# Cross-attention with a routed expert layer: the context also brought in transposed by DMA

### What does this kernel compute?

```python
def attention(q, k, v, Wq, bq, Wk, bk, Wv, bv):          # k = v = ctx_1024 (32, 375, 256)
    qp = einsum('bsd,ed->bse', q, Wq) + bq               # 64 wide
    kp = einsum('bsd,ed->bse', k, Wk) + bk
    vp = einsum('bsd,ed->bse', v, Wv) + bv               # 256 wide
    z = sigmoid(einsum('bqe,bke->bqk', qp, kp) / sqrt(64))
    return einsum('bqk,bkd->bqd', z, vp)

x = x + tanh(g_xattn[0]) * attention(layernorm(x), ctx_1024, ctx_1024, Wq, bq, Wk, bk, Wv, bv)
x = x + tanh(g_ffn[0]) * expert_layer(layernorm(x), ...)
```

### What does the change do?

The host also hands over the context with features on rows (`ctxT_rows`, for each batch 128 rows of 2 x 375 values). A third DMA per batch (384 KB) brings it into `ctxT`, which now has four slots as `ctx_sb` has. The six transposes and the two ScalarE evictions of each batch are left out; the key projection waits for the DMA, and z times context now waits itself for the load of the rows. In the prologue the transposed context of batch 0 is loaded ahead of the weights, its rows behind them.

```diff
--- before.py
+++ after.py
@@ -86,7 +86,7 @@
             self.engine.wait_ge(sem, v)
 
 
-def build(nc, x, ctx_rows, g2, wqT, bq, wkT, bk, wvT, bv, wr, norms, wg, wu, wd, fwg, fwu, fwd, out):
+def build(nc, x, ctx_rows, ctxT_rows, g2, wqT, bq, wkT, bk, wvT, bv, wr, norms, wg, wu, wd, fwg, fwu, fwd, out):
     stack = ExitStack()
     with stack:
         def sb(name, shape, dt=F32):
@@ -133,7 +133,7 @@
         rs1 = sb("rs1", [S, 2, 1])
         y_sb = sb("y_sb", [S, 2, H])
         yT = sb("yT", [128, 2, S])
-        ctxT = sb("ctxT", [128, 2, C])
+        ctxT = sb("ctxT", [128, 4, 2, C])
         kpT = sb("kpT", [QK, C])
         qpT = sb("qpT", [QK, S])
         z_sb = sb("z_sb", [KC, 2, 3, S])
@@ -221,7 +221,6 @@
         yo = sb("yo", [128, 2, H])
 
         bank = [stack.enter_context(nc.psum_tensor(f"bank{i}", [128, 512], F32)) for i in range(8)]
-        ps_c0, ps_c1 = bank[0], bank[1]
         ps_q, ps_k, ps_s, ps_v, ps_o, ps_r = bank[2:8]
 
         r_logit = ps_r[0:S, 0:E]
@@ -231,7 +230,7 @@
         r_tot = ps_s[:, 0:E + 2]
 
         names = ("proj_in const_in c_gp c_dve c_tanh dve_own act_own pool_own "
-                 "st1 rs1_ok y_ok yT_ps c0_ps c1_ps yT_ok c0_ok c1_ok kp_ps qp_ps kp_ok qp_ok s_ps z_ok "
+                 "st1 rs1_ok y_ok yT_ps yT_ok kp_ps qp_ps kp_ok qp_ok s_ps z_ok "
                  "av_ps av_hi av_ok wv_hi wv_ok o_ps x1_ok st2 rs3_ok h_ok base_ok zs_ok inv_ok inv_rd hT_ps hT_ok lg_ps lg_ok "
                  "top_ok ex_ok pos_ps pos_rd cnt2_ok pos2_ps pos2_rd wd_ok lc_ok hlo_ok hot_ok carried tab_ps tab_ok ext_out "
                  "tot_ps plan_ok rows_ok fill_out raw_gu raw_dn gu_hi gu_split wd_hi wd_split gT_ps gT_hi gT_ok wi_ok hw_ok yo_ok yo_free "
@@ -239,6 +238,7 @@
         s = {n: sem(n) for n in names}
         x_in = [sem(f"x_in{i}") for i in range(4)]
         ctx_in = [sem(f"ctx_in{i}") for i in range(4)]
+        ctxT_in = [sem(f"ctxT_in{i}") for i in range(4)]
         h_out = [sem(f"h_out{i}") for i in range(2)]
         base_out = [sem(f"base_out{i}") for i in range(2)]
         hg_in = [sem(f"hg_in{i}") for i in range(2)]
@@ -285,14 +285,20 @@
                 sp.dma_start(ctx_sb[S:KC, slot],
                              ctx_rows[bass.ds(ctx_row + 3 * S, C - 3 * S), :].rearrange("(p c) d -> p c d", c=3)).then_inc(ctx_in[slot], 16)
 
+            def load_ctxT(row, slot):
+
+                sp.dma_start(ctxT[:, slot], ctxT_rows[bass.ds(row, 128), :].rearrange("p (h c) -> p h c", h=2)).then_inc(ctxT_in[slot], 16)
+
             load_x(0, 0)
-            load_ctx(0, 0)
+            load_ctxT(0, 0)
             sp.dma_start(wk_sb[:], wkT.rearrange("(k p) d -> p k d", p=128)).then_inc(s["proj_in"], 16)
             sp.dma_start(wq_sb[:], wqT.rearrange("(k p) d -> p k d", p=128)).then_inc(s["proj_in"], 16)
             with nc.allow_non_contiguous_dma(reason="small constants"):
                 sp.dma_start(bq_sb[:], bq.rearrange("(p o) -> p o", o=1)).then_inc(s["proj_in"], 16)
                 sp.dma_start(bk_sb[:], bk.rearrange("(p o) -> p o", o=1)).then_inc(s["proj_in"], 16)
+            load_ctx(0, 0)
             load_x(S, 1)
+            load_ctxT(128, 1)
             load_ctx(C, 1)
             sp.dma_start(wv_sb[:], wvT.rearrange("(k p) d -> p k d", p=128)).then_inc(s["const_in"], 16)
             with nc.allow_non_contiguous_dma(reason="small constants"):
@@ -300,6 +306,7 @@
                 sp.dma_start(bv_sb[:], bv.rearrange("(o a) -> o a", o=1).to_broadcast([KC, H])).then_inc(s["const_in"], 16)
             sp.dma_start(wr_sb[:], wr.rearrange("(k p) d -> p k d", p=128)).then_inc(s["const_in"], 16)
             load_x(2 * S, 2)
+            load_ctxT(2 * 128, 2)
             load_ctx(2 * C, 2)
 
             sp.wait_ge(s["c_gp"], 1)
@@ -341,6 +348,7 @@
                     if there(j, k, 3):
 
                         n.wait(s["av_ps"], 4, k)
+                        load_ctxT(4 * 128 * j + (k + 3) * 128, (k + 3) % 4)
                         load_ctx(G * C * j + (k + 3) * C, (k + 3) % 4)
                         n.wait(s["x1_ok"], 4, k)
                         load_x(G * S * j + (k + 3) * S, (k + 3) % 4)
@@ -496,10 +504,6 @@
             def head(n, k, off):
 
                 c = k + off + 1
-                n.wait(s["c0_ps"], 4, c)
-                sc.activation(ctxT[:, 0, :], ps_c0[:, 0:C], ACT.Copy).then_inc(s["c0_ok"], 1)
-                n.wait(s["c1_ps"], 4, c)
-                sc.activation(ctxT[:, 1, :], ps_c1[:, 0:C], ACT.Copy).then_inc(s["c1_ok"], 1)
                 n.wait(s["yT_ps"], 4, c)
                 sc.activation(yT[:], ps_q[:, 0:2 * S].rearrange("p (k q) -> p k q", k=2), ACT.Copy).then_inc(s["yT_ok"], 1)
 
@@ -956,13 +960,7 @@
                 return t.matmul(o, l, r, start=first, stop=last)
 
             def transposes(n, k, off):
-                slot, p, c = (k + off) % 4, (k + off) % 2, k + off + 1
-                n.wait(ctx_in[slot], 32, 32 * ((k + off) // 4 + 1))
-                for h, bk_ in enumerate((ps_c0, ps_c1)):
-                    n.wait(s[f"c{h}_ok"], 4, c - 1)
-                    for i in range(3):
-                        last = t.transpose(bk_[:, i * KC:(i + 1) * KC], ctx_sb[:, slot, i, h * 128:(h + 1) * 128], ident[0:KC, 0:KC])
-                    last.then_inc(s[f"c{h}_ps"], 1)
+                p, c = (k + off) % 2, k + off + 1
                 n.wait(s["y_ok"], 4, c)
                 n.wait(s["qp_ok"], 4, c - 1)
                 for h in range(2):
@@ -970,12 +968,11 @@
                 last.then_inc(s["yT_ps"], 1)
 
             def projections(n, k, off):
-                c = k + off + 1
-                n.wait(s["c0_ok"], 4, c)
-                n.wait(s["c1_ok"], 4, c)
+                slot, c = (k + off) % 4, k + off + 1
+                n.wait(ctxT_in[slot], 16, 16 * ((k + off) // 4 + 1))
                 n.wait(s["kp_ok"], 4, c - 1)
                 for h in range(2):
-                    last = mm(ps_k[0:QK, 0:C], wk_sb[:, h, :], ctxT[:, h, :], h == 0, h == 1)
+                    last = mm(ps_k[0:QK, 0:C], wk_sb[:, h, :], ctxT[:, slot, h, :], h == 0, h == 1)
                 last.then_inc(s["kp_ps"], 1)
                 n.wait(s["yT_ok"], 4, c)
                 for h in range(2):
@@ -1032,6 +1029,7 @@
                         mm(ps_o[0:S, 0:H], zs[:], bv_sb[:], False, True).then_inc(s["o_ps"], 1)
                     if there(j, k, 0):
                         slot = k % 4
+                        n.wait(ctx_in[slot], 32, 32 * (k // 4 + 1))
                         n.wait(s["z_ok"], 4, k + 1)
                         n.wait(s["hT_ok"], 4, k - 1)
                         for h in range(2):
@@ -1145,6 +1143,7 @@
     arrays = {
         "x": a["x"].reshape(N, H),
         "ctx_rows": a["ctx_1024"].reshape(B * C, H),
+        "ctxT_rows": a["ctx_1024"].reshape(B, KC, 3, 2, 128).transpose(0, 4, 3, 2, 1).reshape(B * 128, 2 * C),
         "g2": _np.concatenate([a["g_xattn"], a["g_ffn"]]),
         "wqT": a["L0_xattn_Wq"].T, "bq": a["L0_xattn_bq"],
         "wkT": a["L0_xattn_Wk"].T, "bk": a["L0_xattn_bk"],
```

### What did one profiled run look like?

How to read it: one execution, slowest core, us unless ns; L and a number is a source line. 1 busy time by engine, 2 the same in 40 slices (tenths; PEclk the granted TensorE clock), 3 DMA queues, 4 the chain that set the end, 5 groups by cost and what they waited for, 6 DMA issues and landing times.

```text
span 585.5 us, 13118 instructions
## 1 busy us (share of the span) xinstructions
PE 513.1 (88%) x3760; PEld 454.7 (78%) x3761; DVE 374.6 (64%) x1227; ACT 280.0 (48%) x705; POOL 375.2 (64%) x708
## 2 busy tenths in 40 slices
PE   5999999999999999943999899999898998899640
PEld 3878788888888887742998899898898988889530
DVE  2336877676767675765667775867768577766530
ACT  4444574747474747334544643624535344533210
POOL 2556666666666666521477767767677776767765
PEclk9899999999999999955799899999999999999865
DMA  6264333423333335100336452543535334333333
GB/s 181 62 199 113 99 104 99 110 91 109 92 105 94 104 92 176 37 22 22 104 53 159 87 126 56 114 104 55 145 62 149 64 55 101 64 51 59 55 54 51
DMA packets 44504, 53.81 MB, mean 92 GB/s; under 512 B 10982, under 2 KB 34275, under 8 KB 44483
## 3 DMA queue, kind: packets, MB, share of 16 engines
q1 hardware_dynamic: 33154, 37.32, 21.7%
q0 software_dynamic: 11328, 16.24, 16.9%
HBM read 38.11 MB, written 15.43 MB: 91 GB/s over the span
## 4 chain that ended last, share of the span: by engine, by line
issue 14%; POOL 13%; PE 12%; DVE 10%; DMA 5%; POOLq 3%; ACT 2%; DVEq 1%; ACTq 0%
PE bank L956 12%; POOL hw L460 4%; POOL hg L451 4%; DMA out<-yo,sidx_now 3%; POOL out L471 3%; DVE act L906 3%; DVE prod L902 1%; DMA hg<-payload,gidx_now 1%; POOLq L457 1%; DVE wu_sb L748 1%; POOL sidx_now L469 1%; POOL sidx_u L453 1%; ACT act L600 1%; ACT off L520 1%; POOL gidx_now L449 1%
## 5 line engine op out<-in xcount | busy, mean ns | idle before, releaser
L471 POOL DMA_INDIRECT out<-yo,sidx_now x58 | 95.2, 1642 | 22.7 <-POOL sidx_now L469 13.9
L956 PE MATMUL bank<-wd_sb,act 128*128 128x256 f32 x642 | 92.8, 292 | 15.2 <-DVE act L906 15.0
L956 PE MATMUL bank<-hgT,wg_sb 128*128 128x256 f32 x642 | 97.6, 289 | 7.5 <-issue 5.5
L604 ACT ACTIVATE gel<-bank 128x256 f32<-128x256 f32 x107 | 40.9, 382 | 125.3 <-PE bank L956 125.2
L956 PEld LDWEIGHTS bank<-wd_sb,act 128*128 128x128 f32 x642 | 81.0, 192 | 23.8 <-DVE act L906 16.6
L956 PE MATMUL bank<-hgT,wu_sb 128*128 128x256 f32 x642 | 95.7, 286 | 0.0
L956 PEld LDWEIGHTS bank<-hgT,wg_sb 128*128 128x128 f32 x642 | 86.6, 195 | 9.4 <-issue 7.5
L956 PEld LDWEIGHTS bank<-hgT,wu_sb 128*128 128x128 f32 x642 | 86.1, 194 | 0.0
L451 POOL DMA_INDIRECT hg<-payload,gidx_now x62 | 62.4, 1006 | 27.1 <-POOL gidx_now L449 17.1
L906 DVE TENSOR_TENSOR act<-prod,act 128x256 fp32r<-128x256 f32 x107 | 67.8, 644 | 3.3 <-ACT act L600 1.7
L902 DVE TENSOR_TENSOR prod<-gel,bank 128x256 f32<-128x256 f32 x107 | 44.0, 419 | 37.0 <-ACT gel L604 32.5
(11 more groups left out here) (177 smaller groups left out, 998.3 us busy)
## 6 DMA issues: line engine op xcount, KB each, us to landing
ctx_sb<-ctx_rows SPq DMA_DIRECT2D x32, 336.0 KB
raw_g<-wg SPq DMA_DIRECT2D x8, 512.0 KB, 4.3
raw_u<-wu SPq DMA_DIRECT2D x8, 512.0 KB, 5.1
raw_d<-wd SPq DMA_DIRECT2D x8, 512.0 KB, 3.7
x_sb<-x SPq DMA_DIRECT2D x32, 112.0 KB, 2.5
payload<-h_sb SPq DMA_DIRECT2D x32, 112.0 KB, 1.9
out<-base SPq DMA_DIRECT2D x32, 112.0 KB, 1.9
ctx_sb<-ctx_rows SPq DMA_DIRECT2D x32, 39.0 KB
```

The source lines that it names most:

```text
L471: gp.indirect_dma_start(out=out, out_offset=bass.IndirectOffsetOnAxis(ap=sidx_now[:, i:i + 1], axis=0), in_=yo[:, i, :], in_offset=None, c ...
L604: sc.activation(gel[:, f, :], bank[1 + f][:, 0:UNIT], ACT.Gelu).then_inc(gel_ok[f], 1)
L956: return t.matmul(o, l, r, start=first, stop=last)
```

### What were the times without the change?

| | |
|---|---|
| median of 3 runs | 587.86 us (586.87 to 590.84) |
| span of the profiled execution | 585.5 us |
| TensorE busy (matmul / weight load) | 513.1 / 454.7 us |
| VectorE, GpSimd, ScalarE busy | 374.6, 375.2, 280.0 us |
| moved by DMA | 53.81 MB, mean 92 GB/s |
| load of x, issue to landing (median) | 2.5 us |

### Did it help?

New time over old: 1.0249, so slower.

The changed kernel takes 602.32 us (median of 4 runs, 599.83 to 604.04) against 587.37 us before: ratio 1.0249, interval 1.0203 to 1.0295. It was forecast at 580 us, and became slower. The profiled execution spans 600.0 us (before 585.5).

A forecast was written before the change was run, and what follows sets the result against it. TensorE was taken to limit the attention stage; from 587.9 us, 7.4 us (18 x 0.41) and about 1 us at the start came off, 8.4 in all, giving 579.5, stated as 580 us, range 575 to 586.

The forecast's parts named there:

- TensorE will just stand idle where the transposes were: no gain: Attention stage, 12 steps with one-hot rows: y's transposes still wait for the query projection's eviction, so nothing is gained.
- x has several us to land, so I hold that unlikely: Attention stage loads: x landing 0.7 us late in 30 steps would cost 21 us, about 601 us; held unlikely.
- The gain in the steps without one-hot rows: Attention stage, 18 of 30 steps preparing a later batch: 0.55 less about 0.14 us hand-over each, 7.4 us in all.
- the 21 us that its matmuls seem to take: Attention stage: six transposes take 0.67 us on the path per batch, 21 us over 32 batches; less than half expected.
- The 1 us that the start was to give: Start of the kernel: two sets of transposes leave a chain of waits, about 1 us gained, an estimate.
- the limit set by the eviction of the query projection: Attention stage: y's transposes wait for this eviction, so only 0.55 us less about 0.14 us hand-over can go per step.
- nearly the expert stage: Expert stage, over half of the time: claimed to be untouched by the change.

### Why was the prediction wrong?

The forecast was 580 us (575 to 586) and a gain; the kernel took 602.32 us against 587.37. The loss has two causes of about equal size. TensorE's granted clock fell to half after idle that the change opened, which cost about 7.8 us (so much sooner the middle of the attention stage is through when the idle is filled: 136.82 instead of 144.63 us). And x landed late for VectorE behind the larger loads, which cost about 7.5 us (so much sooner the expert stage begins when x is issued first: at 281.28 instead of 288.82 us). Putting dummy transposes back into the idle brought the changed kernel to 593.58 us, issuing x first to 591.76 us, and both together to 583.5 us, 0.8% under the kernel before.

Below, the middle of the attention stage is the stretch from the scores of batch 10 to those of batch 29, 19 steps, among them the third and fourth steps of five groups; the two ends are what lies before it and between it and the expert stage.

**The step that failed first: "TensorE will just stand idle where the transposes were: no gain".** The forecast saw that in the 12 steps in which ScalarE also builds one-hot rows the transposes of y must wait for ScalarE's eviction of the query projection, and that TensorE would idle there; in the trace after, it idles 0.56 us. But it set the price of this idle at nothing. In four of these five groups TensorE's granted clock went from 2.4 to 1.2 GHz shortly after the second such gap and stayed there for 3 to 7 us. The step in which this happens took 10.0, 8.4, 8.4 and 8.4 us, and 6.83 us in the one group in which it did not: (10.02 + 3 x 8.39) - 4 x 6.83 = 7.9 us. The run with six dummy transposes per gap, which nobody reads, took back 7.8 us in the middle (136.82 instead of 144.63 us), with the same traffic. The rival, that the traffic disturbs TensorE, falls twice: in the kernel before with the extra load alone (596.67 us) the clock stayed full in the middle, which took 139.50 us (139.44 before), and in the changed kernel without the extra loads in its steps the middle took 144.86 us, at half clock in places.

**The second: "x has several us to land, so I hold that unlikely".** The forecast itself named the rival that the added load makes x late for VectorE, and priced it at about 601 us. That this is near the 602.32 us measured is luck: it was added up from 0.7 us in each of 30 steps, and the steps in the middle lost nothing to it (0.06 us in 19 steps with the extra load alone). It was put aside on the 104 GB/s from 80 to 150 us, so on those steps. At the two ends it was wrong to do so, where one queue also carries an expert's weights (1.5 MB each). There x of batch 5, behind the weights and two context loads, was issued at 32.93 us, VectorE took it up at 40.64 us, and TensorE waited 3.75 us. At the far end x of batch 31, behind the second expert's weights, was issued at 231.72 us and taken up at 237.98 us; TensorE waited 1.53 us for y and 1.39 us more behind it. After both stalls the granted clock was at half for some us (0.77 on average from 45 to 50 us, where it read 1.00 before, and 0.50 from 242 to 248 us), and that is part of the 7.5 us. With x issued first, all bytes kept, the ends were 3.8 and 3.8 us shorter, though at the far end the second expert's weights had moved as well. The Trainium skill ("DMA: Bandwidth & Descriptors", Queues, rings and completion order) says that each DMA engine takes a ring's descriptors in their order; the trace agrees, in that what helped x was its place in the queue. The extra load is not the only parent of the lateness near 40 us: without it TensorE still waited 2.52 us there, with it alone, the transposes kept, 1.71 us, and in the kernel before 0.58 us.

**The gain in the steps without one-hot rows was mis-sized.** Forecast: 0.41 us in each of 18 steps. In the middle the third step of a group gained 0.38 us (7.21 to 6.83), the fourth only 0.09 (7.22 to 7.13) in four of the five groups, since there the scores come 0.60 instead of 0.29 us after the transposes of y and the trace names nothing that they waited for; in the fifth it gained 0.34. With the clock held up, the middle's 19 steps gained 139.44 - 136.82 = 2.6 us. So even a change without these two costs was worth a fraction of the 21 us that its matmuls seem to take. The 1 us that the start was to give, an estimate, was there for the first scores (10.98 instead of 11.79 us) and gone at those of batch 1 (20.51 instead of 20.20 us).

**What held:** the limit set by the eviction of the query projection (TensorE waited for it 14 times in the trace after, 7.9 us in all, and ten of these waits lie in the middle), and nearly the expert stage, which begins 13.0 us later and lasts 1.5 us longer in the profiled executions, of the 14.5 us between them.

**Open:** why one group of the changed kernel kept its clock while all five lost it without the extra loads and also with x first, what is left in the fourth steps, and how little filler would do. Of the mended kernel's gain a part may be due to x first alone: the old kernel, in which x of batch 5 was late for VectorE too, was not tried with that order.

### What carries over to other kernels?

Work taken off the busiest engine is worth only the time until the next wait that it had hidden, and what is left becomes idle; on TensorE, look whether the granted clock survives that idle before calling it free. A load added to a queue can look free by the mean rate: find the smallest transfer behind it that an engine waits for soon, above all where weights share the queue, and issue that first. When one change loses time in two ways, a run for each half and a mend for each cause, read by stretches as well as by totals, shows whether they add.

### What was not expected of the hardware?

Two idle gaps of 0.56 us, about 7 us apart, with TensorE busy all the time around them, were enough for the granted clock to halve: it did so in four of five groups, and in five of five without the extra loads in the steps and with x issued first. It never did in these steps while the gaps held transposes, the context's in the kernel before or the identity's in the filled one; with them the granted clock was 1.00 from 85 to 235 us. How long a single gap lasts did not settle it: in the changed kernel a wait of 0.98 us that ended at 65.24 us left the clock at 1.00 up to 72 us, and with x issued first one of 1.28 us that ended at 59.85 us was followed by half clock.
